# Two graph convolutions summed by chunks of destination nodes with one-hot products, in place of scatter-adds by blocks of edges

## What was changed

The edges are sorted, so the edges of a chunk of nodes are a run. A new phase, `chunk_tables`, writes (src, dst, weight) of all edges to HBM in order, finds where the edges of each chunk start, loads 640 of them from there (five tiles of 128) with one DMA for each chunk, and turns them so that each tile lies along the partitions. For each tile, `windows` gives the range of nodes of the chunk in which its destinations are expected, with a margin of 4.4 deviations; for 100,000 nodes the five ranges are 360, 504, 576, 432 and 208 nodes wide, 2080 in all. A convolution now goes by chunks of nodes: GpSimd gathers five tiles of source rows, VectorE marks for each tile which node of its range each edge goes to, and TensorE adds, in PSUM, the transposes of the chunk's own rows and the products of the gathered rows with the marks. What is left there is the transposed sum, which is copied and multiplied with W as before. Nothing is scattered, and the first normalisation and convolution 1 no longer store a second copy for an accumulator. If an edge lies outside of its range, the kernel takes the paths that go over edges and nodes apart, for all layers. The places for the scatters, which convolution 1 had computed for all layers, are now computed in attention 1.

```diff
+TILES = 5
+ROOM = TILES * P
+MARGIN = 4.4
+HOTS = 3
+def windows(n_nodes, n_edges):
+    each = n_nodes / n_edges
+    out = []
+    for i in range(TILES):
+        low = max(0, P * i * each - MARGIN * each * math.sqrt(P * i))
+        high = min(CHUNK, P * (i + 1) * each + MARGIN * each * math.sqrt(P * (i + 1)))
+        out.append((int(low) // ROWS * ROWS, -(-int(high) // ROWS) * ROWS))
+    assert out[0][0] == 0 and max(high for _, high in out) == CHUNK
+    assert all(out[i][0] <= out[i - 1][1] for i in range(1, TILES))
+    return out
...
+def chunk_tables(nc, k, dst_rows, src_rows, edge_weight, listed, n_blocks, n_chunks, n_nodes, reach):
+    n_pad = n_chunks * CHUNK
+    assert n_blocks <= P and n_chunks <= P
+    with phase(nc, "tables") as (sbuf, psum, sem):
...
+            def load_own(eng, chunks):
+                for c in chunks:
+                    at = eng.value_load(starts[0:1, c:c + 1], min_val=0, max_val=n_blocks * BLOCK)
+                    eng.dma_start(own[c:c + 1, :, :].rearrange("c e a -> c (e a)"),
+                                  listed[bass.ds(at, ROOM), :].rearrange("e a -> (e a)").unsqueeze(0)).then_inc(own_in, 16)
...
+                sp.wait_ge(ordered, 1)
+                sp.dma_start(listed[0:n_blocks * BLOCK, :].rearrange("(b e) a -> b (e a)", e=BLOCK),
+                             in_order[:, :, :].rearrange("b e a -> b (e a)")).then_inc(kept, 16)
+                sp.wait_ge(kept, 32)
+                sp.wait_ge(starts_ready, 1)
+                load_own(sp, range(0, n_chunks, 2))
+            @block.scalar
+            def _(act):
+                act.wait_ge(kept, 32)
+                act.wait_ge(starts_ready, 1)
+                load_own(act, range(1, n_chunks, 2))
...
+                by_tile = [t[:, 0:TILES * n_chunks].rearrange("p (i c) -> p c i", i=TILES) for t in turned]
+                nc.vector.tensor_copy(k["ends"][:, :, 0:TILES], by_tile[0])
+                nc.vector.tensor_scalar(k["ends"][:, :, TILES:], by_tile[1], float(n_pad - 1), None, ALU.min)
+                nc.vector.tensor_copy(k["weights"][:, :, :], by_tile[2])
+                nc.vector.tensor_copy(k["near"][:, :, :], by_tile[3]).then_inc(spread, 1)
...
-def norm_nodes(nc, k, x, table, accumulator, n_chunks):
+def norm_nodes(nc, k, x, table, n_chunks):
...
-                    sp.dma_start(chunk_of(accumulator, n), flat(out[:, s, :, :])).then_inc(stored[s], 16)
...
+def reach_mark(st, nc, dve, k, summed, n, s):
+    if reused(n, HOTS):
+        dve.wait_ge(summed, n - HOTS + 1)
+    for i, (a, b) in enumerate(st["reach"]):
+        last = nc.vector.tensor_scalar(reach_of(st, i, s % HOTS), k["node_numbers"][:, :, a:b],
+                                       k["near"][:, bass.ds(n, 1), i:i + 1].rearrange("p c i -> p (c i)"), None, ALU.is_equal)
+    last.then_inc(st["hot_ready"], 1)
+def ends_copy(nc, act, k, end, fetched, ready, n, s, width):
+    if reused(n, SLOTS):
+        act.wait_ge(fetched, n - SLOTS + 1)
+    nc.scalar.activation(end[:, s, 0:width], k["ends"][:, bass.ds(n, 1), 0:width].rearrange("p c w -> p (c w)"), ACT.Copy).then_inc(ready, 1)
+def gcn_chunks(nc, k, name, reach, table, zero_next, weight, bias, x, outs, n_chunks):
+    with phase(nc, name) as (sbuf, psum, sem):
...
+            @block.sync
+            def _(sp):
+                zero_begin(zero, sp)
+                def load(n, s, turn):
+                    if reused(n, SLOTS):
+                        sp.wait_ge(summed, n - SLOTS + 1)
+                    sp.dma_start(flat(tab[:, s, :, :]), chunk_of(table, n)).then_inc(tab_in[s], 16)
+                    if x is not None:
+                        if reused(n, SLOTS):
+                            sp.wait_ge(finished, n - SLOTS + 1)
+                        sp.dma_start(flat(xs[:, s, :, :]), chunk_of(x, n)).then_inc(x_in[s], 16)
+                def clear(n, s, turn):
+                    if zero["acc"] is not None:
+                        each = zero["part"] // n_chunks
+                        zero_step(zero, sp, n * each, each)
+                def store(n, s, turn):
+                    sp.wait_ge(finished, n + 1)
+                    for out in outs:
+                        sp.dma_start(chunk_of(out, n), flat(result[:, s, :, :])).then_inc(stored[s], 16)
+                walk(sp, n_chunks, [(4, store), (0, load), (0, clear)])
+                zero_end(zero, sp)
+                for s in range(SLOTS):
+                    sp.wait_ge(stored[s], 16 * stores * uses(n_chunks, s))
+            @block.gpsimd
+            def _(pool):
+                def fetch(n, s, turn):
+                    if reused(n, SLOTS):
+                        pool.wait_ge(summed, n - SLOTS + 1)
+                    pool.wait_ge(end_ready, n + 1)
+                    pool.sem_inc(passed)
+                    gather(pool, rows[:, s, :, :], table, end[:, s, :], TILES, gathered[s])
+                walk(pool, n_chunks, [(0, fetch)])
+            @block.vector
+            def _(dve):
+                zero_fill(zero, nc)
+                def add_bias(n, s, turn):
+                    dve.wait_ge(multiplied, n + 1)
+                    if reused(n, 2):
+                        dve.wait_ge(finished, n - 1)
+                    for r in range(ROWS):
+                        last = nc.vector.scalar_tensor_tensor(out=y[:, s % 2, r, :], in0=banks(product[s % 2][:, :, :])[:, r, :],
+                                                              scalar=k["dis"][:, bass.ds(n * ROWS + r, 1)], in1=bias,
+                                                              op0=ALU.mult, op1=ALU.add)
+                    last.then_inc(biased, 1)
+                def add_own(n, s, turn):
+                    dve.wait_ge(biased, n + 1)
+                    dve.wait_ge(x_in[s], (turn + 1) * 16)
+                    if reused(n, SLOTS):
+                        dve.wait_ge(stored[s], turn * 16 * stores)
+                    nc.vector.scalar_tensor_tensor(out=flat(result[:, s, :, :]), in0=flat(y[:, s % 2, :, :]), scalar=0.0,
+                                                   in1=flat(xs[:, s, :, :]), op0=ALU.max, op1=ALU.add).then_inc(finished, 1)
+                walk(dve, n_chunks, [(0, lambda n, s, turn: reach_mark(hot, nc, dve, k, summed, n, s)), (2, add_bias)]
+                     + ([(2, add_own)] if x is not None else []))
+            @block.tensor
+            def _(pe):
+                def total(n, s, turn):
+                    pe.wait_ge(tab_in[s], (turn + 1) * 16)
+                    if reused(n, 2):
+                        pe.wait_ge(copied, n - 1)
+                    for r in range(ROWS):
+                        nc.tensor.matmul(banks(sums[s % 2][:, :, :])[:, r, :], tab[:, s, r, :], k["identity"][:, :], is_transpose=True,
+                                         start=r % LANES == 0, stop=False)
+                    pe.wait_ge(hot["hot_ready"], n + 1)
+                    pe.wait_ge(gathered[s], (turn + 1) * TILES * 16)
+                    for i, (a, b) in enumerate(hot["reach"]):
+                        for h in range(2):
+                            last = nc.tensor.matmul(sums[s % 2][:, h, :].rearrange("p (r q) -> p r q", q=P)[:, :, a:b], rows[:, s, i, :],
+                                                    reach_of(hot, i, s % HOTS)[:, h * LANES:(h + 1) * LANES, :],
+                                                    start=False, stop=i == TILES - 1)
+                    last.then_inc(summed, 1)
+                def multiply(n, s, turn):
+                    pe.wait_ge(copied, n + 1)
+                    if reused(n, 2):
+                        pe.wait_ge(biased, n - 1)
+                    for r in range(ROWS):
+                        last = nc.tensor.matmul(banks(product[s % 2][:, :, :])[:, r, :], sum_T[:, s % 2, r, :], weight, start=True, stop=True)
+                    last.then_inc(multiplied, 1)
+                walk(pe, n_chunks, [(0, total), (1, multiply)])
+            @block.scalar
+            def _(act):
+                def copy(n, s, turn):
+                    act.wait_ge(summed, n + 1)
+                    if reused(n, 2):
+                        act.wait_ge(multiplied, n - 1)
+                    nc.scalar.activation(flat(sum_T[:, s % 2, :, :]), sums[s % 2][:, :, :].rearrange("p b w -> p (b w)"),
+                                         ACT.Copy).then_inc(copied, 1)
+                def rectify(n, s, turn):
+                    act.wait_ge(biased, n + 1)
+                    if reused(n, SLOTS):
+                        act.wait_ge(stored[s], turn * 16 * stores)
+                    for r in range(ROWS):
+                        last = nc.scalar.activation(result[:, s, r, :], y[:, s % 2, r, :], ACT.Relu,
+                                                    scale=k["dis"][:, bass.ds(n * ROWS + r, 1)])
+                    last.then_inc(finished, 1)
+                walk(act, n_chunks, [(0, lambda n, s, turn: ends_copy(nc, act, k, end, summed, end_ready, n, s, TILES)),
```

(112 more changed lines are left out.)

92 lines of the change are left out of this document (added).

## What the kernel has to compute

```python
def _gcn_layer(x, src, dst, norm, W, b):      # src, dst with a loop edge for each node
    h = x @ W
    msg = h[src] * norm[:, None]              # norm = rsqrt(deg[src]) * rsqrt(deg[dst])
    return segment_sum(msg, dst) + b
h = relu(_gcn_layer(x, src, dst, norm, W1, b1))
h = relu(_gcn_layer(h, src, dst, norm, W2, b2))
...
x = x + h
h = relu(layernorm(x))
x = x + attention_1(h, edge_weight1, src, dst) # and so on
```

## The kernel as it stood

| | |
|---|---|
| median time, 3 runs | 9909.4 us (9895.91 to 9911.9) |
| span of the profiled execution | 9901.2 us |
| busy over the span: PE, DVE, ACT, POOL | 65%, 54%, 46%, 60% |
| products with W in both convolutions, L818 PE | 425.2 us, two instructions to a product: 1568 products |
| transposes in both convolutions, L808 PE | 204.4 us, 1568 transposes |
| comparison of destinations, L529 DVE, 512, 384, 256 and 128 columns | 493, 443, 382 and 300 ns |
| places for the scatter, L540 DVE, the same columns | 688, 556, 420 and 294 ns |
| bias, L779 DVE; copy, L831 ACT; ReLU, L841 ACT | 343 ns; 1017 ns; 389 ns |
| granted PE clock at 1000 to 1500 us; at 5000 to 5500 us | 0.76; 0.96 |

### Profiler output for the unedited kernel

The page is one execution under the profiler, slowest core; times in us unless marked ns, Lnnn a source line. Parts: engine busy times, 40 slices in busy tenths (PEclk is TensorE's granted clock), DMA queues, the critical chain, the costliest instruction groups (busy, mean ns, idle before and its releaser), DMA issues. The chain is left out here.

```text
span 9901.2 us, 133476 instructions
## 1 busy us (share of the span) xinstructions
PE 6442.6 (65%) x33125; PEld 4915.7 (50%) x33125; DVE 5342.3 (54%) x19346; ACT 4528.1 (46%) x10009; POOL 5918.8 (60%) x4715
## 2 busy tenths in 40 slices
PE   6015555445455466777679974589999996666656
PEld 2015554444454455555554433466666664545456
DVE  8644444323333466666666642366666645555568
ACT  1852332311111266666653332356666655444479
POOL 0038888677777678777740000477777747888810
PEclk9557777767777788888889985678888877777789
DMA  1977777777778566666655569666666654444479
GB/s 46 373 252 175 182 187 181 197 199 218 221 212 219 163 167 179 175 179 181 173 151 153 153 217 359 196 172 177 176 181 181 177 154 79 71 71 71 68 269 361
DMA packets 958258, 1810.38 MB, mean 183 GB/s; under 512 B 216771, under 2 KB 467843, under 8 KB 957830
## 3 DMA queue, kind: packets, MB, share of 16 engines
q1 hardware_dynamic: 587910, 1495.60, 43.9%
q0 software_dynamic: 370048, 311.79, 21.3%
HBM read 999.45 MB, written 807.37 MB: 182 GB/s over the span
## 5 line engine op out<-in xcount | busy, mean ns | idle before, releaser
L611 POOL DMA_INDIRECT l_together_rows<-x,l_together_end x1568 | 1566.8, 999 | 1698.8 <-DMA l_together_end<-in_ends 1188.3
L577 PE MATMUL gcn_together_merge_psum<-gcn_together_rows,gcn_together_same 128*128 128x128 f32 x3920 | 774.1, 382 | 1715.2 <-DMA gcn_together_rows<-gcn_table,gcn_together_end 1709.3
L577 PEld LDWEIGHTS gcn_together_merge_psum<-gcn_together_rows,gcn_together_same 128*128 128x128 f32 x3920 | 731.2, 289 | 1757.8 <-issue 1079.8
L604 POOL DMA_INDIRECT gcn_sum<-gcn_together_sums,gcn_together_target x784 | 1261.6, 1609 | 290.2 <-issue 228.9
L604 POOL DMA_INDIRECT l_sum<-l_together_sums,l_together_target x784 | 1254.5, 1600 | 281.5 <-issue 240.3
L611 POOL DMA_INDIRECT gcn_together_rows<-gcn_table,gcn_together_end x784 | 798.5, 1018 | 911.0 <-DMA gcn_together_end<-in_ends 673.0
L779 DVE SCALAR_TENSOR_TENSOR gcn_together_y<-gcn_together_product,const_dis,const_rows 128x128 f32<-128x128 f32 x1568 | 423.3, 343 | 1410.5 <-PE gcn_together_product L818 786.7
L589 ACT ACTIVATE gcn_together_sums<-gcn_together_merge_psum 128x512 f32<-128x512 f32 x196 | 117.0, 597 | 1868.1 <-PE gcn_together_merge_psum L577 1204.6
L972 PE MATMUL l_together_kv<-const_matrices,l_together_edge_normed_T 128*128 128x256 f32 x1568 | 650.7, 544 | 423.0 <-DVE l_together_message L949 421.4
L146 DVE BATCH_NORM_STATS2 l_together_edge_ln_stats<-l_together_rows 128x6 f32<-128x128 f32 x1568 | 322.0, 278 | 998.2 <-DMA l_together_rows<-x,l_together_end 998.2
L604 POOL DMA_INDIRECT l_sum<-l_edges_sums,l_edges_target x392 | 646.1, 1648 | 133.6 <-issue 117.0
(11 more groups left out here) (225 smaller groups left out, 15507.9 us busy)
## 6 DMA issues: line engine op xcount, KB each, us to landing
l_together_acc<-l_sum SPq DMA_DIRECT2D x196, 544.0 KB, 6.0
gcn_together_acc<-gcn_sum SPq DMA_DIRECT2D x196, 512.0 KB, 6.0
l_together_xs<-x SPq DMA_DIRECT2D x196, 512.0 KB, 5.1
l_sum<-gcn_together_zeros SPq DMA_DIRECT2D x197, 272.0 KB, 4.9
l_sum<-l_together_zeros SPq DMA_DIRECT2D x197, 272.0 KB
norm_nodes_xs<-in_x SPq DMA_DIRECT2D x98, 512.0 KB, 5.8
gcn_table<-norm_nodes_out SPq DMA_DIRECT2D x98, 512.0 KB, 4.1
gcn_sum<-norm_nodes_out SPq DMA_DIRECT2D x98, 512.0 KB, 5.0
```

The source lines that it names most:

```text
L577: last = nc.tensor.matmul(st["psum"][:, to // 2, at:at + st["width"]], st["same"][:, s % 2, lane, to * P:(to + 1) * P], message(lane), sta ...
L604: pool.indirect_dma_start(accumulator, bass.IndirectOffsetOnAxis(ap=st["target"][:, s, lane:lane + 1], axis=0), st["sums"][:, s % 2, lane, ...
L611: pool.indirect_dma_start(rows[:, lane, :], None, table, bass.IndirectOffsetOnAxis(ap=numbers[:, lane:lane + 1], axis=0)).then_inc(done, 16)
```

## On the chip

Run time went down by 11.8%.

The changed kernel took 8737.39 us (median of 4 runs, 8730.26 to 8743.69) against 9909.86 us for the kernel before: a ratio of 0.8821, 95% interval 0.881 to 0.8832. The profiled execution has a span of 8728.6 us, 1172.6 us less than before.

A forecast was written before the change was run, and what follows sets the result against it. GpSimd's scatters and gathers bound the convolutions before, TensorE (layer 1) and the transfer queues (layer 2) after. 9909 less 1050 for convolutions and 70 for normalisation, plus 110 for tables and 40 for attention 1, gave about 8940 us, range 8700 to 9170.

The forecast's parts named there:

- added costs: Outside the convolutions: 98 small dependent table loads on two queues, 110 us, and scatter places computed in attention 1, 40 us.
- a saving that did not come: First normalisation: losing one of two stores leaves ScalarE as its limit, 357 us busy in about 450, saving 70 us.
- the first step: Both convolutions before: GpSimd sets the pace, four scatters 7.9 us plus four gathers 5.5 us, 13.4 us a block.
- the second: Convolutions after: TensorE limits layer 1 at 7.3 us a chunk, the queues layer 2 at 8.8 us; together 1580 us.
- GpSimd's own term: Convolutions after: five gathers at 1.38 us each hold GpSimd for 6.9 us a chunk.
- The two oversized terms: Convolutions after: TensorE's 7.3 us a chunk in layer 1 and the queues' 8.8 us in layer 2.
- TensorE's term: Layer 1 after: one-hot products 4.6 us, other products 2.2, transposes 1.0: 7.8 us, some 7.3 if the clock rises.
- the queues' term: Layer 2 after: 2.13 MB plain at 344 GB/s, 0.33 MB gathered at 148: 6.2+2.2 = 8.4 us, 8.8 with share not full.
- The tables: New table phase before the convolutions: 98 small dependent loads on two queues add an estimated 110 us.
- Computing the places in attention 1: Attention 1: about 2.8 us more VectorE work a block, beside a GpSimd 80% busy and near its limit, adds 40 us.
- The slower way: All layers: one edge outside its window forces the path apart, some 11500 us; chance of slower 0.02.

## Looking back

### Why the prediction was right, and where it was off

The forecast was 8940 us (8700 to 9170), faster; measured were 8737.39 us, 37 us above the lower end of the range. The main cause is what it named: the pace of both convolutions is GpSimd's issue of indirect transfers, and the change takes it from eight a block to five a chunk. Before, four gathers and four scatter-adds with their gaps came to 13.4 us; after, five gathers come to 6.58 us in convolution 1 and 6.94 in convolution 2. Over both, 2662.0 us became 1376.0 us, and that 1286 us is more than the whole gain of 1172. The forecast is 203 us above the time: 236 from the convolutions (204 of them after the change, 32 because the 2630 us summed for before were 2662), 21 and 18 from added costs that were smaller, less 68 from a saving that did not come and 4 that the rest of the kernel took more. So the first step, which engine sets the pace and what its scatters cost, was right in its mechanism; the second, what sets the pace once they are gone, was not, and the time fell into the range because the limits named there lay only 0.7 and 1.9 us a chunk above the true pace.

- **The scatters are the cause, shown both ways.** With the scatters alone left out of the kernel before (old accumulators, merges and all other traffic kept), it fell from 9933.88 to 8794.45 us. With four scatter-adds of zeros a chunk put back into the changed kernel, it rose to 10215.14 us, above the kernel before. The first of these still moves the bytes that the change saves, and the second does all the TensorE work of the change, so neither those bytes nor TensorE are the main cause.
- **Which limit comes after the scatters: the step that failed.** The forecast took TensorE (7.3 us a chunk) as the limit of convolution 1 and the transfer queues (8.8 us) as that of convolution 2, with GpSimd's 6.9 us below both. GpSimd's own term was the nearest in both: measured were 6.58 and 6.94 us, with GpSimd never idle beyond its gaps. With half of the one-hot products left out on TensorE, the kernel took 8764.78 us, a ratio of 0.8821 to the kernel before and so that of the change; with one gather of five left out as well it took 8538.56 us, 226 less: by their timelines convolution 1 lost 128 us and convolution 2 lost 101. In convolution 2 the transfer queues are full beside GpSimd, and how much of its pace is theirs stays open (below). The two oversized terms put the convolutions at 1580 us; they took 204 less, though some 50 us of filling and draining (98×(6.58+6.94) = 1325 of 1376 us) stood in no term.
- **Why TensorE's term was too large.** Its prices came from rows at clocks of 0.76 to 0.85, shaved by half a microsecond. At a granted clock of 0.99 over both convolutions, one-hot products, products with W and transposes have records of 752.6, 385.8 and 205.1 us over 196 chunks, 6.85 us a chunk where 7.8 was summed, and they partly overlap: 96.63 us in 100 us of 15.2 chunks is 6.4 us. TensorE is close behind GpSimd, which needs 6.58.
- **Why the queues' term was too large.** Gathered bytes were priced at 148 GB/s, the mean of the whole queue with its scatter-adds in it. In convolution 2 after the change that queue holds gathers alone. Another 0.4 us were added because the queues' share (busy time of the 16 DMA engines) never would be full; it reached 1.01 there, as it had in the first normalisation before. Packets and GB/s over 600 us of it, then packets, MB and share of each queue:

```profile
DMA packets 75636, 211.34 MB, mean 352 GB/s; under 512 B 13757, under 2 KB 13757, under 8 KB 75630
...
q1 hardware_dynamic: 61859, 183.03, 85.0%
q0 software_dynamic: 13771, 28.23, 14.8%
```

28.23 MB in 14.8% of 600 us is 318 GB/s, and 183.03 MB in 85.0% is 359 GB/s. By these, 2.13 and 0.33 MB make 5.9+1.0 = 7.0 us, not 8.8. That equals the period of 6.94 us, and GpSimd is full as well. It isn't a fixed rate, though: without the fifth gather, 64 KB, with the one-hot products already halved, a chunk was a full 1.1 us shorter (5.95 against 7.09 us), at 396 GB/s. What lengthens a gather there from 1013 to 1089 ns on average (the median stays at 952 ns), full queues or something that comes with them, stays open. A full GpSimd is not needed for it: in the kernel before without its scatters, convolution 2 also has a share of 1.01, GpSimd is idle beyond its gaps (170 gathers, busy 185.3 us of 300), and a gather takes 1090 ns.
- **The first normalisation gave nothing back.** 70 us were forecast from one store fewer, with ScalarE's 357 us of busy time as what is left; it went from 425.0 to 423.5 us. The same 100 us before, with the columns, and after:

```profile
core 0: us, PE busy (x) PEld busy (x) DVE busy (x) ACT busy (x) POOL busy (x), PEclk, DMA share, GB/s
...
400.00:500.00 100.00, 0.00 (x0) 0.00 (x0) 60.62 (x353) 84.55 (x237) 0.00 (x0) 0.50 1.01 373
```

```profile
400.00:500.00 100.00, 0.00 (x0) 0.00 (x0) 60.31 (x354) 84.58 (x237) 0.00 (x0) 0.50 0.70 246
```

The queues fell from a share of 1.01 to 0.70, ScalarE stayed at 84.6 us of 100 with 237 instructions. The queues were full, and yet not what the stage waited for: a chunk takes 4.22 us on average in both kernels, and ScalarE and VectorE pass it to and fro in that time. In the timeline after the change, from one of the first chunks, which take 4.05 us:

```profile
318.61 0.17 DVE L647 TENSOR_TENSOR norm_nodes_scale<-norm_nodes_ln_scale,const_dis 128x8 f32<-128x8 f32 x1 [1.35 <-ACT norm_nodes_ln_scale L209]
...
319.01 3.18 ACT L672 ACTIVATE norm_nodes_out<-norm_nodes_xs,norm_nodes_ln_shift,norm_nodes_scale 128x128 f32<-128x128 f32 x8 [0.44 <-DVE norm_nodes_ln_shift L650]
```

What the forecast left out is ScalarE's wait for VectorE, 0.44 us in this chunk.
- **The added costs were right in kind and smaller.** The tables took 89.1 us (110 forecast, without a row to price it by), of which the 98 dependent loads on two queues take 65. In the timeline (start, duration, engine):

```profile
start us, us, engine line op out<-in xcount [idle before <-releaser]
230.30 58.98 SPq L488 DMA_DIRECT2D tables_own<-listed  x48
230.35 64.28 ACTq L488 DMA_DIRECT2D tables_own<-listed  x48
295.86 0.64 DVE L548 TENSOR_SCALAR tables_own_near<-tables_own,tables_first 98x640 f32<-98x640 f32 x1 [70.42 <-DMA tables_own<-listed]
...
307.10 0.15 DVE L579 TENSOR_TENSOR const_in_time<-const_in_time,tables_all_near 1x1 int32<-1x1 int32 x1
```

Computing the places in attention 1 added 21.5 us (40 forecast): VectorE rose from 64% to 75% busy. GpSimd is shown 80% busy there before and after and is full too: gathers and scatter-adds with their gaps come to 1401.7 us of 1400 before and 1401.6 after. It issued 917 of them in that time in place of 923, by estimate 12 of the 21.5 us.
- **The slower way did not happen.** The changed convolutions ran, so no edge fell outside its range.

How a gather's row is to be read, in the timeline of convolution 1 after the change:

```profile
start us, us, engine line op out<-in xcount [idle before <-releaser]
...
1108.40 0.95 POOL L801 DMA_INDIRECT gcn_rows<-gcn_table,gcn_end  x1 [0.30 <-issue]
...
1110.91 0.95 POOL L801 DMA_INDIRECT gcn_rows<-gcn_table,gcn_end  x1 [0.30 <-issue]
1112.17 0.95 POOL L801 DMA_INDIRECT gcn_rows<-gcn_table,gcn_end  x1 [0.30 <-issue]
...
1112.46 1.73 PE L1197 MATMUL gcn_sums<-gcn_hot,gcn_rows 128*128 128x180 f32 x8 [1.15 <-DMA gcn_rows<-gcn_table,gcn_end]
...
1113.42 1.15 POOL L801 DMA_INDIRECT gcn_rows<-gcn_table,gcn_end  x1 [0.30 <-issue]
```

The last three gathers start 1.25 us apart, 0.95 us and a gap of 0.30. TensorE's products at 1112.46 wait for gathered rows. They are the first of the 57th chunk (1120 products, 20 a chunk, stand before them), and the fifth and last gather of that chunk, the 285th of all, is the row at 1108.40, which ends at 1109.35. The Trainium skill, "Perfetto Trace Analysis", section "DMA Instruction — SWDGE (GPSIMD)", says that the profiler's end of such an instruction is when the last descriptor is written, not when the data have moved. The trace agrees: the release comes 3.1 us behind the end of that gather's row, while GpSimd had gone on to the next chunk. So 1 us of a gather is GpSimd's own time, and buffers, however many, don't hide it.

### What to carry to other kernels

Where GpSimd issues many indirect transfers of 128 rows, count them and add the gap that follows each one (0.30 us here): an engine shown 77% busy can be full, as GpSimd was, and one shown 97% busy, as TensorE was, need not set the time; the list of waits and a run with less work on the engine tell. (Attention 1, which still scatters, has GpSimd full in the same way; no run here changes it.) When the limit goes away, price the next ones with rows at the clock and queue mix that will hold then, and compare with what remains on the engine that was the limit; here its own remainder was the floor. A store taken away from a stage with full queues is worth nothing if two engines that hand a chunk to and fro set the stage's time.

### What the runs showed of the hardware

- A gather of 128 rows of 512 bytes holds GpSimd for 0.97 to 1.03 us on average, a scatter-add of as many for 1.59 to 1.61, each followed by 0.30 us; with the transfer queues at a share of 0.96 to 1.03 the gather takes 1.09 to 1.16 us on average.
- The same TensorE work ran at a granted clock of 1.00 (2.4 GHz throughout) when TensorE was 97% busy, and at 0.74, a mixture of 2.4 and 1.2 GHz, when GpSimd's scatters left it waiting, 62% busy. The clock did not set the time: with half of the one-hot products left out it fell to 0.88 in convolution 1 and the time stayed.
- A share of 1.00 of the queues isn't one rate: 356 GB/s (at 1.01) in convolution 2 after the change with five gathers a chunk, 396 (at 1.03) with four and half of the one-hot products, and 373 (at 1.01) in the normalisation before, where all transfers were of 512 KB.
